# Second batch's attention scaled inside the last expert steps, last down product in its own bank, gates reloaded in another order, last sums split

**Trace summary.** How to read it: one execution, slowest core, us unless ns; L and a number is a source line. 1 busy time by engine, 2 the same in 40 slices (tenths; PEclk the granted TensorE clock), 3 DMA queues, 4 the chain that set the end, 5 groups by cost and what they waited for, 6 DMA issues and landing times.

```text
span 86.8 us, 2133 instructions
## 1 busy us (share of the span) xinstructions
PE 78.1 (90%) x620; PEld 68.6 (79%) x620; DVE 64.6 (74%) x228; ACT 48.9 (56%) x139; POOL 52.3 (60%) x86
## 2 busy tenths in 40 slices
PE   0796999969999999999999999999999899999920
PEld 0785999826477778999999999999999766779810
DVE  0299976799999989089786777677785579994970
ACT  0617987569534879971535364634535469948400
POOL 6946587992007787778773007876776876029930
PEclk9999999999999999999999999999999999999997
DMA  0993299999994343343234000011110111178465
GB/s 16 250 232 109 74 357 317 290 348 354 258 315 125 119 121 91 94 125 110 83 110 125 8 0 30 30 60 40 59 60 30 60 60 34 48 212 261 121 188 175
DMA packets 12058, 11.93 MB, mean 137 GB/s; under 512 B 1032, under 2 KB 9744, under 8 KB 12048
## 3 DMA queue, kind: packets, MB, share of 16 engines
q1 hardware_dynamic: 10464, 8.59, 32.2%
q0 software_dynamic: 1280, 3.15, 12.0%
q10 hardware_dynamic: 304, 0.07, 0.9%
HBM read 7.61 MB, written 4.19 MB: 136 GB/s over the span
## 4 chain that ended last, share of the span: by engine, by line
PE 57%; DMA 11%; DVE 9%; issue 6%; POOL 5%; ACT 5%; SPq 3%; DVEq 0%; POOLq 0%
PE banks L1101 24%; PE banks L1123 10%; PE banks L1001 6%; DMA wv<-in_L_attn_WV_dram 6%; PE banks L1036 5%; POOL gate_dram L389 3%; DMA gate_tok<-gate_dram 3%; PE banks L1013 3%; DMA gate_dram<-gate,token_of 3%; DVE gate_tok L867 2%; PE banks L927 2%; PE banks L1073 2%; SPq L285 2%; POOL xs L359 1%; ACT xnT L450 1%
## 5 line engine op out<-in xcount | busy, mean ns | idle before, releaser
L1101 PE MATMUL banks<-rowsT,up_cur 128*128 x184 | 24.6, 277 | 0.0
L1101 PEld LDWEIGHTS banks<-rowsT,up_cur 128*128 128x128 f32 x184 | 22.4, 192 | 0.3 <-issue 0.2
L389 POOL DMA_INDIRECT gate_dram<-gate,token_of x16 | 16.0, 1001 | 10.9 <-ACT gate L541 10.3
L384 POOL DMA_INDIRECT rows<-rows_dram,token_of x16 | 15.5, 970 | 10.8 <-DVE token_of L706 6.2
L534 ACT ACTIVATE silu_g<-banks 128x256 f32<-128x256 f32 x23 | 8.8, 382 | 16.5 <-PE banks L1101 16.5
L828 DVE TENSOR_TENSOR hidT<-banks,silu_g 128x256 f32<-128x256 f32 x23 | 9.7, 423 | 9.4 <-ACT silu_g L534 7.9
L1123 PE MATMUL banks<-down,hidT 128*128 x92 | 14.0, 277 | 0.3 <-DVE rows L835 0.3
L1123 PEld LDWEIGHTS banks<-down,hidT 128*128 128x128 f32 x92 | 12.0, 192 | 0.5 <-issue 0.5
L1001 PE MATMUL banks<-xnT,zT 128*128 128x128 f32 (+3 forms) x32 | 11.6, 453 | 0.7 <-ACT zT L411 0.7
L1036 PE MATMUL banks<-values,probT 128*128 128x128 f32 x80 | 11.9, 279 | 0.0
L1036 PEld LDWEIGHTS banks<-values,probT 128*128 128x128 f32 x80 | 10.2, 192 | 1.0 <-ACT probT L418 0.7
(11 more groups left out here) (120 smaller groups left out, 123.3 us busy)
## 6 DMA issues: line engine op xcount, KB each, us to landing
up<-in_L_ffn_up_w_dram SPq DMA_DIRECT2D x1, 2048.0 KB, 9.5
rows_dram<-rows_out SPq DMA_DIRECT2D x4, 512.0 KB, 4.5
x<-in_L_attn_x_dram SPq DMA_DIRECT2D x4, 256.0 KB, 4.5
gate_tok<-gate_dram SPq DMA_DIRECT2D x4, 256.0 KB, 3.9
out_dram<-gate_tok SPq DMA_DIRECT2D x3, 256.0 KB, 2.3
rows<-rows_dram,token_of POOLq DMA_INDIRECT x16, 2.7
gate_dram<-gate,token_of POOLq DMA_INDIRECT x16, 2.2
out_dram<-gate_tok SPq DMA_DIRECT2D x1, 192.0 KB, 2.6
```

Of the source, the lines that this page charges most:

```text
L384: g.indirect_dma_start(rows[:, t, :], None, rows_dram, bass.IndirectOffsetOnAxis(token_of[:, t:t + 1], 0)).then_inc(gathered[t], 16)
L389: g.indirect_dma_start(gate_dram, bass.IndirectOffsetOnAxis(token_of[:, t:t + 1], 0), gate[:, t, :], None).then_inc(scattered, 16)
L1101: last = m.matmul(up_bank[t % 2][:, c * P:(c + 1) * P], up_cur[:, t % 3, c * P:(c + 1) * P], tile_at(rowsT, tiles[t]), start=True, stop=True)
```

**Old kernel.**

| | us |
|---|---|
| time, median of 3 | 88.45 |
| the profiled execution's own time | 88.49 |
| its span, first to last instruction | 86.8 |
| TensorE busy | 78.1 (90%) |
| VectorE busy | 64.6 (74%) |
| ScalarE busy | 48.9 (56%) |
| GpSimd busy | 52.3 (60%) |

**Reference program.**

```python
xn = layernorm(x)
# causal attention on xn
q, k, v = xn @ WQ.T, xn @ WK.T, xn @ WV.T
s = softmax(where(tril(q @ k.T / sqrt(128)) == 0, -inf, ...)) @ v
# each token through the expert whose centroid is nearest
xr = rms_norm(xn, scale)
e = argmin(dist2(xr, centroids))
a, g = split(xr @ up_w[e], 2)
ffn = (a * silu(g)) @ down_w[e] + xn
out = x + s * silu(ffn)
```

**Modification.** VectorE scales the attention of the second batch (`finish_attention(1)`) in step 21 (`PAIRS - 2`), with the reciprocal of its row sums one step ahead, and no longer in the middle of the late attention. That frees the second attention bank, and the last down product goes there: it waits for the scaled attention and not for the sum of the pair two before it. SyncE reloads the batches' gates in the order 0, 2, 1, 3 and stores the second batch's result last. The fourth batch's additions are split: tiles 12 and 13 before the last reciprocal, then tile 14 alone.

```diff
--- before.py
+++ after.py
@@ -196,6 +196,10 @@
         rowsT_bank = [bank[7], bank[2]]
         down_bank = bank[3:5]
 
+        def down_at(t):
+
+            return attn_bank[1][:, 0:D] if t == PAIRS - 1 else down_bank[t % 2][:, 0:D]
+
         POOL_BATCHES = 2
         EARLY = 2 * TB
 
@@ -281,13 +285,13 @@
                          down_in.rearrange("e (c p) d -> p e c d", p=P)).then_inc(down_loaded, 16)
 
             sp.wait_ge(scattered, 16 * NT)
-            for b in range(B):
+            for b in [0, 2, 1, 3]:
                 sp.dma_start(gate_tok[:, b * TB:(b + 1) * TB, :], gate_tiles[:, b * TB:(b + 1) * TB, :]
                              ).then_inc(gates_loaded[b], 16)
             parts = [(b * TB, (b + 1) * TB) for b in range(B - 1)] + [(NT - TB, NT - 1), (NT - 1, NT)]
-            for b in [0, 2, 1, 3, 4]:
+            for b in [0, 2, 3, 4, 1]:
                 first, end = parts[b]
-                sp.wait_ge(result_ready[b], 1)
+                sp.wait_ge(result_ready[b], 2 if b == B - 1 else 1)
                 sp.dma_start(out_tiles[:, first:end, :], gate_tok[:, first:end, :]).then_inc(stored, 16)
             sp.wait_ge(stored, 16 * (B + 1))
 
@@ -753,10 +757,13 @@
                                        -SCALE, -SCALE * MAX_FLOOR, ALU.add, ALU.min, neg_max[:, n:n + 1]
                                        ).then_inc(masked_ready, 1)
 
-            def finish_attention(b):
+            def invert_row_sums(b):
                 tiles = slice(b * TB, (b + 1) * TB)
                 dve.wait_ge(prob_ready, (b + 1) * TB)
                 v.reciprocal(row_inv[:, tiles], row_sum[:, tiles]).then_inc(row_inv_ready, 1)
+
+            def finish_attention(b):
+                tiles = slice(b * TB, (b + 1) * TB)
                 dve.wait_ge(row_inv_ready, b + 1)
                 dve.wait_ge(attn_psum, (b + 1) * TB)
                 v.tensor_tensor(attn[:, tiles, :], attn_bank[b % 2][:, :].rearrange("p (i d) -> p i d", d=D),
@@ -768,8 +775,6 @@
                     mask_zeros(n)
                 if n < end:
                     find_max(n)
-                if n == NT - TB:
-                    finish_attention(1)
 
             square_xT(ON_PE - 1)
             for i in range(ON_PE * TB, NT):
@@ -832,11 +837,16 @@
                     dve.wait_ge(down_psum, t + 1)
                     if t >= 1:
                         dve.wait_ge(mixed_ready, t)
-                    v.scalar_tensor_tensor(out=mixed_at(tiles[t]), in0=down_bank[t % 2][:, 0:D],
+                    v.scalar_tensor_tensor(out=mixed_at(tiles[t]), in0=down_at(t),
                                            scalar=pair_mask[:, t:t + 1], in1=mixed_at(tiles[t]),
                                            op0=ALU.mult, op1=ALU.add).then_inc(mixed_ready, 1)
                 if n == -1:
+                    invert_row_sums(0)
                     finish_attention(0)
+                if n == PAIRS - 3:
+                    invert_row_sums(1)
+                if n == PAIRS - 2:
+                    finish_attention(1)
                 if n == 0:
                     mask_pairs()
 
@@ -878,9 +888,10 @@
                 multiply(n)
             add_input(third, last, result_ready[B - 2])
             multiply(NT - 3)
+            add_input(last, NT - 2, result_ready[B - 1])
             invert_sums(NT - 2, NT)
             multiply(NT - 2)
-            add_input(last, NT - 1, result_ready[B - 1])
+            add_input(NT - 2, NT - 1, result_ready[B - 1])
             multiply(NT - 1)
             add_input(NT - 1, NT, result_ready[B])
 
@@ -1117,10 +1128,12 @@
                     if t < 2:
                         pe.wait_ge(down_loaded, 16)
                         pe.wait_ge(probT_ready, EARLY)
+                    elif t == PAIRS - 1:
+                        pe.wait_ge(attn_ready, 2)
                     else:
                         pe.wait_ge(mixed_ready, t - 1)
                     for c in range(HC):
-                        last = m.matmul(down_bank[t % 2][:, 0:D], hidT[:, t % 3, c, :],
+                        last = m.matmul(down_at(t), hidT[:, t % 3, c, :],
                                         down[:, bass.ds(down_starts[t] + c * D, D)], start=(c == 0), stop=(c == HC - 1))
                     last.then_inc(down_psum, 1)
                 if n in DRAIN and n >= 0:
```

**Forecast.** The prediction took the end to be bound by scatter before reload, then VectorE's tail and the last store. VectorE's end moves about 0.9 us, some 0.5 reaches the end: 88.45 less 0.5, about 87.95 us, range 87.3 to 88.6.

**Effect.** Run time went up by 2.2%.

The changed kernel takes 91.38 us (median of 4 runs, 90.05 to 92.52) against 88.48 us of the kernel before beside it (4 runs, 88.26 to 89.62). The ratio is 1.022, with a 95% interval of 1.013 to 1.030. A second comparison gave 1.031 (1.023 to 1.038). The change makes the kernel slower by 2 to 3%.

A forecast was written before the change was run, and what follows sets the result against it.

The forecast's parts named there:

- The scatter pace is not touched, so the first reload lands where it did: Gate scatter to DRAM before the closing part: its pace and the first reload's landing were to stay unchanged.
- The reload of the third batch: Gate reloads: third batch reloaded second, one 256 KB transfer earlier; VectorE's tail starts 1.0 us earlier, near 79.0.
- The moved scaling and the down product in its own bank: Late attention: scaling (0.69 us) moves into VectorE's idle time; last down product gains some 0.3, TensorE's value weighting perhaps 0.4.
- The split additions: VectorE's closing sums for the fourth batch: splitting them was to save about 0.2 us ahead of the last product.
- Most of that is not cashed in: Closing stores: of VectorE's 0.9 us gain only 0.4 to 0.5 reaches the end, as the 256 KB store goes last.
- The strongest way to the other side: Closing part: VectorE's additions lengthen GpSimd's two products by 0.4 each, GpSimd ends near 84.2, time 88.8 us.

The follow-up runs named there:

- after, again: The changed kernel itself, unaltered, run once more beside the others on their chip; ratio 1.031 (1.023 to 1.038), 4 runs from 90.87 to 91.52 us.
- after, GpSimd one column: The changed kernel with GpSimd's product and sum for the second batch cut to one feature column of 128; ratio 0.996 (0.991 to 1.001), median 90.20 us.
- after, TensorE written out: The changed kernel with 16 of TensorE's 32 dummy starting matmuls written out instead of looped, 32 more instructions; median 90.83 us of 4 runs.

**Why the prediction was wrong.**

The forecast was 87.95 us, a little faster, with 88.6 us at the most; measured were 91.38. Two causes of about the same size, 1.25 and 1.34 us, stand behind the slowdown, and together they make the 2.6 us between the profiled spans (86.76 and 89.35).

- **Main cause, the closing part.** From the landing of the last scatter to the end the changed kernel needs 13.43 us instead of 12.18, and four traces with the whole change agree within 0.08, one of them with its last scatter on time. Two parts share this. The store of the second batch, 256 KB, is issued last: in the kernel before, that order alone lengthened the stretch behind VectorE's last addition from 2.65 to 3.23 us; put back in the changed kernel, the stretch fell from 3.21 to 2.16 us and the time came level with the kernel before (ratio 0.9995, 0.993 to 1.006). The split additions hold VectorE up by 0.65 us: its early addition waits for GpSimd's. With them in one piece again the part from the landing to the end took 12.57 us, and the ratio was 1.004 (0.999 to 1.010).
- **Second cause, the last scatter.** It lands 3.57 us after its issue instead of 2.23, since one of its sixteen parts starts only where a 16 KB instruction fetch ends, as if both used one DMA engine. With 12 writes to an unused tile more in VectorE's program, the changed kernel had its scatter landing after 2.24 us, and its median was 1.26 us lower (89.74 against 91.00 on one chip), at a ratio to the kernel before of 1.013. The closing part alone would give about that: 1.25 of 88.8 us are 1.4%. But the same 12 writes in the kernel before gave a ratio of 1.014 (1.004 to 1.024) on four runs from 88.01 to 90.20 us, so this agreement proves little; the landing and the spans of the traces carry the argument.

The steps of the prediction, one by one:

- "The scatter pace is not touched, so the first reload lands where it did": the first half held, the last scatter was issued at 72.35 in both. The second half failed. The traces show the landing 1.34 us later. That a landing could move without its issue was no term of the sum; it was put at nothing.
- The reload of the third batch was to let VectorE's closing part start 1.0 us earlier, an estimate with no row behind it. Counted from the landing it started 1.6 us earlier (79.72 - 75.92 = 3.80 against 80.00 - 74.58 = 5.42). But the fifth product belongs to the fourth batch, whose reload lands last in both kernels, and the first addition stands behind it: it started 5.93 us after the landing instead of 6.72, only 0.8 earlier. And there it fell into GpSimd's product and took 1.51 us instead of 0.68, so that it ended 7.44 us after the landing instead of 7.40. Nothing was left of the gain; in the five traces with this order of reloads and the split additions the first addition ended at 7.34 to 7.44. With the additions in one piece it ended at 7.22 in the one trace, and VectorE's work at 9.34 instead of 9.53 to 9.58.
- The moved scaling and the down product in its own bank did what was forecast. VectorE's product behind the scaling still started at 68.09, its first late instruction came at 69.99 instead of 70.30, and TensorE's weighting of values ended at 82.57 instead of 82.88. None of it was on the path behind the last scatter: with this part alone VectorE ended 9.58 us after the landing against 9.53, and the ratio was 0.9998 (0.995 to 1.005).
- The split additions were to save 0.2 us. They cost 0.65: from the end of the first addition to the end of the last, VectorE needed 2.78 us with them, in each of five traces, 2.12 with the additions in one piece again, and 2.13 before the change. This is the term with the wrong sign. The early 128x256 addition waited for GpSimd's addition and took 1.11 us instead of 0.42, and the reciprocal, the product and the next addition stood behind it. In one piece the addition came when GpSimd was nearly through. The split did not even let the 192 KB store go earlier: it was issued 0.56 us ahead of VectorE's end with the additions split (and the old order of stores) and before the change alike.
- "Most of that is not cashed in", as the large store is issued last: the right mechanism. It was weighed against a VectorE end of 83.2 us that never came. VectorE's end was 86.14, GpSimd had been through at 84.48, and the large store then waited for nothing but its turn behind the small one: what was to hide the reordering was gone, and it cost 1.05 us.
- The strongest way to the other side, at 88.8 us, named the right contention, and for the most part the wrong loser. It had each of GpSimd's two closing instructions lengthened by 0.4 us. GpSimd's product took 1.27 us as ever and only its addition grew, to 1.59. It was VectorE's additions that waited, 0.83 and 0.69 us, and the late scatter was no part of it.

The Trainium skill, SBUF — State Buffer, section on SBUF's two separate sides, says that VectorE instructions with two SBUF inputs and GpSimd instructions share a port pair as an exclusive lock, which the one that starts first holds for its whole instruction. The traces agree: VectorE's 128x512 addition took 1.51 us when it started inside GpSimd's product and 0.68 when GpSimd had only one column of work and was idle by then, and its products, which read one operand from PSUM, took 0.34 to 0.35 us in each case.

The Trainium skill, Runtime: NRT & Kernel Launch, section on the mechanics of instruction fetch, has engines refill their instructions in 16 KiB blocks by DMA while they run, and calls the cost mostly hidden. The packets are there in the traces, five of 16 KB in each kernel. One of them delayed the scatter, and this cost was not hidden: 0.9 to 2.1 us more from issue to landing in seven traces. Beside them the traces show five instruction packets of 8 KB on another queue, so not every refill here is of 16 KB.

Two things stay open. Which engine's fetch it is, and why the change brings it ahead of the scatter's last packets, was not found: counted from the scatter's issue it came no earlier with 32 instructions more in TensorE's program, nor with 12 in VectorE's. The last 8 KB packet did come earlier with the 12 writes, at 70.13 us instead of 72.03 in the kernel before and at 70.34 instead of 71.45 in the changed one, when VectorE had begun its 322nd to 325th recorded instruction each time. So VectorE's own refills are most likely those of 8 KB, and the late one of 16 KB is another engine's. Nor is it known how often that fetch meets the scatter in runs without a trace. In seven traces of kernels with the moved scaling and without the 12 writes the scatter was late each time, in the four others it never was; but the ten times of the kernel with the moved scaling alone reach down to 88.02 us, and those of the changed kernel with its old order of stores to 88.25, so it cannot be late in all runs of these. The ratios of 1.022 and 1.031 lie 0.7 to 1.5 us above what the closing part explains, and that rest is put down to the scatter by two traces and by the run with the 12 writes, not by a run that moves the fetch and nothing else.

**What to carry to other kernels.**

Work brought forward on an engine pays only up to the next thing that everything behind it needs: look which transfer the first addition or store really waits for, before the ones ahead of it are made faster. Where VectorE and GpSimd close a kernel side by side, place VectorE's two-input SBUF instructions in GpSimd's gaps and put its products from PSUM beside GpSimd's work; splitting an addition moves it in time and can move it into a wait. Let the smallest store be issued last where nothing else hides a large one, and read a tail from the landing that opens it, since that separates what a change does to the tail from what moved the landing.

**What the runs showed of the hardware that was not expected.**

- A scatter's packet comes behind an instruction fetch. The late data packet of the last scatter started where the fetch ended, within 0.03 us, in each of the seven traces with a late scatter. Start and end of the fetch, and start of that packet, from the records of the traces, in us:

```
                                fetch             late packet
after                           73.50 to 74.84    74.82
after, again                    73.52 to 74.65    74.64
moved scaling alone             73.13 to 74.39    74.38
after, old order of stores      74.29 to 75.50    75.48
after, additions in one piece   75.35 to 76.28    76.26
after, GpSimd one column        73.29 to 74.22    74.21
after, TensorE written out      73.70 to 74.70    74.70
```

- Whoever starts second waits for the end of the other's instruction, on either side: GpSimd's 128x512 addition took 1.27 us alone and 1.59 to 1.82 when a VectorE addition had started first or with it. What gives it away is the ends, which keep their distance whatever the starts: in ten traces GpSimd's addition ended 1.12 or 1.13 us after VectorE's 128x512 one, and in the seven in which that one had started well inside GpSimd's product, it ended 0.55 us after the product.
- Times of the unchanged kernel spread from 88.02 to 90.72 us, one run of 94.92 aside. The stretch behind the last scatter's landing, in contrast, was the same within 0.02 us in the two traces of it (12.18 and, with 12 writes at the start, 12.19).
